# Graph attention with mask and layer norm: one turning for both tiles of a step, with the reciprocals as a 65th block

**Profile.** One profiled execution on the slowest core, in us unless ns is written; L12 is line 12 of the kernel. 1 busy time (PEld: TensorE's weight loads), 2 busy tenths in 40 slices (PEclk: granted clock), 3 DMA queues, 4 the chain that ended last, 5 costly groups with the idle time before them and its releaser, 6 DMA issues.

```text
span 3507.4 us, 108218 instructions
## 1 busy us (share of the span) xinstructions
PE 3310.2 (94%) x45280; PEld 2461.7 (70%) x45280; DVE 2720.6 (78%) x3653; ACT 2052.3 (59%) x3460; POOL 1758.3 (50%) x1401
## 2 busy tenths in 40 slices
PE   8999999999997989999999999999999999999997
PEld 6888888888885666666666666666666666666665
DVE  3333333333334999999999999999999999999996
ACT  1000000000002778888888888888888888888884
POOL 0200000000001457768777687776877778777665
PEclk9999999999998999999999999999999999999999
DMA  5644444444443555656556665565656656566553
GB/s 156 189 120 117 135 125 119 119 140 119 117 136 98 154 149 170 180 172 180 173 170 180 172 181 171 170 182 172 178 173 170 181 173 176 173 168 184 163 143 113
DMA packets 385360, 548.85 MB, mean 156 GB/s; under 512 B 194176, under 2 KB 194176, under 8 KB 384896
## 3 DMA queue, kind: packets, MB, share of 16 engines
q1 hardware_dynamic: 384896, 542.35, 53.7%
HBM read 407.38 MB, written 134.74 MB: 155 GB/s over the span
## 4 chain that ended last, share of the span: by engine, by line
DVE 54%; issue 12%; PE 2%; POOL 1%; ACT 0%; DMA 0%; DVEq 0%; POOLq 0%; ACTq 0%
DVE prob_t L960 23%; DVE prob_first L950 16%; DVE prob_second L950 14%; PE score L744 1%; DVE neg_max L950 1%; DVE inv_t L968 0%; PE mixed L760 0%; PE mixed L776 0%; POOL prob_second L729 0%; ACT prob_first L840 0%; DMA att<-in_L_gnn_Wo_dram 0%; PE score L815 0%; POOL inv_std L727 0%; POOL neg_mean L724 0%; POOL qk_part L685 0%
## 5 line engine op out<-in xcount | busy, mean ns | idle before, releaser
L744 PE MATMUL score<-qk_part 64*128 64x512 f32 x6144 | 857.0, 410 | 161.3 <-DVE neg_max L950 156.5
L760 PE MATMUL mixed<-prob_t,v_block 32*64 32x256 f32 x32768 | 982.4, 379 | 3.1 <-issue 2.4
L760 PEld LDWEIGHTS mixed<-prob_t,v_block 32*64 32x64 f32 x32768 | 711.2, 131 | 239.0 <-issue 134.3
L744 PEld LDWEIGHTS score<-qk_part 64*128 64x128 f32 x6144 | 561.8, 186 | 448.4 <-DVE neg_max L950 287.6
L840 ACT ACTIVATE prob_first<-prob_first,neg_max 128x1024 f32<-128x1024 f32 x512 | 585.6, 1144 | 279.4 <-DVE neg_max L950 277.7
L960 DVE STREAM_TRANSPOSE prob_t<-prob_second 128x1024 f32<-128x1024 f32 x512 | 650.3, 1270 | 0.0
L950 DVE CUSTOM_DVE_ANT_0 prob_second<-score,mask 128x1024 f32<-128x1024 f32 x512 | 639.7, 1249 | 0.0
L960 DVE STREAM_TRANSPOSE prob_t<-prob_first 128x1024 f32<-128x1024 f32 x512 | 631.3, 1233 | 4.4 <-ACT prob_first L840 4.3
L950 DVE CUSTOM_DVE_ANT_0 prob_first<-score,mask 128x1024 f32<-128x1024 f32 x512 | 621.9, 1215 | 9.1 <-PE score L744 9.1
L840 ACT ACTIVATE prob_second<-prob_second,neg_max 128x1024 f32<-128x1024 f32 x512 | 586.3, 1145 | 1.6
L258 ACT ACTIVATE xt_hi<-x_raw 128x2048 fp32r<-128x2048 f32 x32 | 61.3, 1916 | 887.9 <-DMA x_raw<-in_x_t_dram 887.9
(11 more groups left out here) (79 smaller groups left out, 4028.8 us busy)
## 6 DMA issues: line engine op xcount, KB each, us to landing
v_block<-v_all SPq DMA_DIRECT2D x1024, 96.0 KB, 2.4
qk_all<-out_qk SPq DMA_DIRECT2D x256, 256.0 KB, 2.4
adj_in<-in_adj_dram SPq DMA_DIRECT2D x128, 512.0 KB, 5.2
qk_part<-qk_all SPq DMA_DIRECT2D x256, 256.0 KB, 4.0
x_raw<-in_x_t_dram SPq DMA_DIRECT2D x32, 1024.0 KB, 7.4
v_all<-out_v SPq DMA_DIRECT2D x512, 64.0 KB, 1.7
qk_part<-qk_all SPq DMA_DIRECT2D x256, 128.0 KB, 3.1
v_block<-v_all SPq DMA_DIRECT2D x512, 64.0 KB, 2.8
```

Source lines behind the costliest of these rows:

```text
L744: last = nc.tensor.matmul(score[e][:, cols], q_part[rows, u % 2, a, s * P:(s + 1) * P], k_part[rows, u % 2, c, cols], start=n == 0, stop=n ...
L760: last = nc.tensor.matmul(mixed[cols, i, 0:QT * BLK], v_block[rows, 2 * j + odd, :], prob_t[rows, u % 2, 2 * j + odd, :, :, :] .rearrange( ...
```

**Old kernel.**

- median of 3 runs: 3513.09 us (3511.36 to 3514.05)
- profiled execution: its time / its span: 3509.16 / 3507.4 us
- busy over the span: PE / DVE / ACT / POOL: 94% / 78% / 59% / 50%
- 1140 to 3460 us (2320 us): PE / DVE / ACT / POOL busy: 2175.38 / 2314.39 / 1949.16 / 1694.51 us
- granted TensorE clock in that stretch: 1.00
- 3460 to 3507.4 us: PE / DVE / ACT / POOL busy: 31.57 / 18.00 / 10.71 / 23.76 us
- POOL row_inv L641, start (duration), two examples: 2174.57 (1.68), 2210.58 (1.68) us
- DVE inv_t L968, start, the same units: 2178.84, 2215.43 us

**Reference program.**

```python
# x: (16, 1024, 512) fp32, adj: (16, 1024, 1024) int32, 8 heads of 64
q = (x @ Wq + bq).reshape(bs, n, 8, 64)
k = (x @ Wk + bk).reshape(bs, n, 8, 64)
v = (x @ Wv + bv).reshape(bs, n, 8, 64)
logits = jnp.einsum('bqhd,bkhd->bhqk', q, k) / np.sqrt(64)
logits = jnp.where((adj > 0)[:, None, :, :], logits, -1e9)
attn = jax.nn.softmax(logits, axis=-1)
out = jnp.einsum('bhqk,bkhd->bqhd', attn, v).reshape(bs, n, 512)
y = x + jax.nn.relu(out @ Wo + bo)
result = (y - mean(y)) / sqrt(var(y) + 1e-5)      # over the last axis
```

**Patch.** Both tiles of a step stand side by side in one buffer, `prob_all`, with 32 more columns behind them, and one instruction turns both at once. The reciprocals of the previous unit are written into these 32 columns of ring slot 0, and in the first step of a unit the turning takes them along as its 65th block; the separate turning is left only for the last unit of all. The turning stands where the turning of the second tile stood. The turned tiles lie in a new order, tile kind outermost, and TensorE reads them as two runs of 128 elements instead of one of 256. For the last eight tiles of the last batch, VectorE subtracts the mean and scales, one tile later than it takes the statistics, and GpSimd only computes the power.

```diff
         v_block = sb("v_block", [P, FJ, HD], F32)
-        prob_first = sb("prob_first", [P, RING, N], F32)
-        prob_second = sb("prob_second", [P, RING, N], F32)
+        prob_all = sb("prob_all", [P, RING, 2 * N + BLK], F32)
         neg_max = sb("neg_max", [P, RING, 2], F32)
         row_sum = sb("row_sum", [P, 2, QT], F32)
-        row_inv = sb("row_inv", [P, BLK], F32)
-        inv_t = sb("inv_t", [P, BLK], F32)
+        row_inv = prob_all[:, 0, 2 * N:2 * N + BLK]
         inv_b = sb("inv_b", [P, N], F32)
         neg_one = sb("neg_one", [P, QT], F32)
-        prob_t = sb("prob_t", [P, 2, FJ, 2, T, BLK], F32)
+        prob_t = sb("prob_t", [P, 2, 2 * FJ + 1, T, BLK], F32)
         att = sb("att", [P, 2, PAIRS, N], F32)
...
         var_eps = sb("var_eps", [P, 1], F32)
-        neg_mean = sb("neg_mean", [P, 1], F32)
         inv_std = sb("inv_std", [P, 1], F32)
         end_mean_var = sb("end_mean_var", [P, ENDS, 2], F32)
+        end_inv_std = sb("end_inv_std", [P, ENDS], F32)
         qk_flat = qk_part[:, :, :, :].rearrange("p a w n -> p (a w n)")
...
         end_x = mask[:, :, :, :].rearrange("p a q n -> p (a q n)").bitcast(F32).rearrange("p (o n) -> p o n", o=QT)
-        end_z = prob_second[:, :, :].rearrange("p a n -> p (a n)").rearrange("p (o n) -> p o n", o=ENDS)
+        end_z = prob_all[:, 0, 0:ENDS * D].rearrange("p (o n) -> p o n", o=ENDS)
         wo_raw = att[:, 0, 0:2, :].rearrange("p a (g n) -> p (a g) n", g=2)
...
         inverted = sem("inverted")
-        inv_turned = sem("inv_turned")
+        last_inv_turned = sem("last_inv_turned")
         inv_out = sem("inv_out")
...
         def prob(t, e):
-            return (prob_second if e else prob_first)[:, t % RING, :]
+            return prob_all[:, t % RING, e * N:(e + 1) * N]
 
...
             def store_inv(b, u):
-                until(sp, inv_turned, b, UNITS, u + 1)
+                if b == LAST and u == UNITS - 1:
+                    sp.wait_ge(last_inv_turned, 1)
+                else:
+                    until(sp, turned, b, STEPS, (u + 1) * T + 1)
                 until(sp, att_kept, b, PAIRS, u // 2 - PAIRS + 1)
...
                     sp.dma_start(inv_row(b, u)[:, :, i, :].rearrange("o c r -> (o c) r"),
-                                 inv_t[i * BLK:i * BLK + QT, :]).then_inc(inv_out, 16)
+                                 prob_t[i * BLK:i * BLK + QT, (u + 1) % 2, 2 * FJ, 0, :]).then_inc(inv_out, 16)
 
...
             nc.gpsimd.memset(neg_one[:, :], -1.0).then_inc(consts, 1)
-            nc.gpsimd.memset(row_inv[:, :], 1.0).then_inc(consts, 1)
+            nc.gpsimd.memset(row_inv, 1.0).then_inc(consts, 1)
 
...
                 until(pool, exped, b, TILES, 2 * T * (u + 1))
-                until(pool, inv_turned, b, UNITS, u)
-                nc.gpsimd.tensor_tensor(row_inv[:, 0:QT], row_sum[:, u % 2, :], neg_one[:, :], ALU.pow
+                until(pool, turned, b, STEPS, u * T + 1)
+                nc.gpsimd.tensor_tensor(prob_all[:, 0, 2 * N:2 * N + QT], row_sum[:, u % 2, :], neg_one[:, :], ALU.pow
                                         ).then_inc(inverted, 1)
...
                 pool.wait_ge(end_ready, o + 1)
-                pool.wait_ge(end_finished, o)
+                pool.wait_ge(end_std, o)
                 nc.gpsimd.tensor_scalar(var_eps[:, :], end_mean_var[:, o % ENDS, 1:2], LN_EPS, None,
                                         ALU.add).then_inc(end_var, 1)
-                nc.gpsimd.tensor_scalar(neg_mean[:, :], end_mean_var[:, o % ENDS, 0:1], -1.0, None,
-                                        ALU.mult).then_inc(end_var, 1)
-                pool.wait_ge(end_var, 2 * (o + 1))
-                nc.gpsimd.tensor_tensor(inv_std[:, :], var_eps[:, :], half_power[:, :], ALU.pow).then_inc(end_std, 1)
-                pool.wait_ge(end_std, o + 1)
-                nc.gpsimd.tensor_scalar(end_z[:, o % ENDS, :], end_z[:, o % ENDS, :], neg_mean[:, :], inv_std[:, :],
-                                        ALU.add, ALU.mult).then_inc(end_finished, 1)
+                pool.wait_ge(end_var, o + 1)
+                if o >= ENDS:
+                    pool.wait_ge(end_finished, o - ENDS + 1)
+                nc.gpsimd.tensor_tensor(end_inv_std[:, o % ENDS:o % ENDS + 1], var_eps[:, :], half_power[:, :], ALU.pow
+                                        ).then_inc(end_std, 1)
 
...
                 if c == 0:
-                    until(pe, turned, b, TILES, (u + 1) * 2 * T)
+                    until(pe, turned, b, STEPS, (u + 1) * T)
                     until(pe, halves_kept, b, PIECES * UNITS, PIECES * u)
...
                             last = nc.tensor.matmul(mixed[cols, i, 0:QT * BLK], v_block[rows, 2 * j + odd, :],
-                                                    prob_t[rows, u % 2, 2 * j + odd, :, :, :]
-                                                    .rearrange("p e t r -> p (e t r)"),
+                                                    prob_t[rows, u % 2, 0:2 * FJ, :, :]
+                                                    .rearrange("p (e j) t r -> p j e (t r)", e=2)[:, 2 * j + odd],
                                                     start=j == 0, stop=j == PAIRED - 1)
...
                     until(dve, scored, b, STEPS, t + 1)
-                until(dve, turned, b, TILES, 2 * (t - RING) + e + 1)
+                if e == 0:
+                    until(dve, turned, b, STEPS, t - RING + 1)
                 nc.vector.tensor_tensor_reduce(out=prob(t, e), in0=score[e][:, :],
...
 
-            def turn(b, t, e):
-                until(dve, exped, b, TILES, 2 * t + e + 1)
+            def turn(b, t):
+
+
                 u = t // T
-                if t % T == 0 and e == 0:
+                blocks = 2 * FJ
+                if t % T == 0:
                     until(dve, part_mixed, b, UNITS * CHUNKS, (u - 1) * CHUNKS)
-                nc.vector.transpose(prob_t[:, u % 2, :, e, t % T, :],
-                                    prob(t, e).rearrange("p (j c) -> p j c", j=FJ)
+                    if not (b is FIRST and u == 0):
+                        until(dve, inverted, b, UNITS, u)
+                        until(dve, inv_out, b, UNITS * KB * 16, (u - 2) * KB * 16)
+                        blocks += 1
+                until(dve, exped, b, TILES, 2 * t + 2)
+                nc.vector.transpose(prob_t[:, u % 2, 0:blocks, t % T, :],
+                                    prob_all[:, t % RING, 0:blocks * BLK].rearrange("p (j c) -> p j c", j=blocks)
                                     ).then_inc(turned, 1)
 
-            def turn_inv(b, u):
-
-                until(dve, inverted, b, UNITS, u + 1)
-                until(dve, inv_out, b, UNITS * KB * 16, u * KB * 16)
-                nc.vector.transpose(inv_t[:, :], row_inv[:, :]).then_inc(inv_turned, 1)
+            def turn_last_inv():
+                dve.wait_ge(inverted, BATCH * UNITS)
+                dve.wait_ge(inv_out, (BATCH * UNITS - 2) * KB * 16)
+                nc.vector.transpose(prob_t[:, 0, 2 * FJ, 0, :], row_inv).then_inc(last_inv_turned, 1)
 
...
                 if t >= 0 and there(b, t, STEPS):
-                    turn(b, t, 1)
-                if there(b, t + 1, STEPS):
-                    turn(b, t + 1, 0)
-                u = t // T - 1
-                if t % T == 0 and there(b, u, UNITS):
-                    turn_inv(b, u)
+                    turn(b, t)
                 if b == LAST and t == STEPS:
+                    turn_last_inv()
                     for g in range(PAIRS - 1):
...
             dve.wait_ge(end_x_in, QT * 16)
+
+            def end_finish(o):
+                zo = end_z[:, o % ENDS, :]
+                dve.wait_ge(end_std, o + 1)
+                nc.vector.tensor_scalar(zo, zo, end_mean_var[:, o % ENDS, 0:1], end_inv_std[:, o % ENDS:o % ENDS + 1],
+                                        ALU.subtract, ALU.mult).then_inc(end_finished, 1)
+
             for o in range(QT):
...
                 nc.vector.bn_aggr(out=end_mean_var[:, o % ENDS, :], in_=stats[:, :]).then_inc(end_ready, 1)
+                if o:
+                    end_finish(o - 1)
+            end_finish(QT - 1)
 
```

**After the run.** New time over old: 1.024, so slower.

| | before | after |
|---|---|---|
| median | 3513.3 us (6 runs) | 3597.98 us (6 runs, 3594.53 to 3598.45) |
| ratio | 1 | 1.024 (95% interval 1.0227 to 1.0253) |
| profiled execution: span | 3507.4 us | 3596.6 us |
| first to last masking instruction of VectorE | 2344.80 us | 2437.14 us |
| last masking instruction to the end of the span | 60.07 us | 56.98 us |

A forecast was written before the change was run, and what follows sets the result against it. VectorE was taken to set the pace between 1140 and 3460 us. Per step +0.145 - 0.05 - 0.015 = +0.08 us at most, 512 times +41 us, or some 25 us; tail slightly shorter: 3541 us, range 3510 to 3562 us.

The forecast's parts named there:

- the wait: Attention stage, VectorE: the mask of tile t+1 waits for the end of the turning directly before; 0.14 to 0.15 us per step.
- The side and the place: Kernel slower by 0.8%, lost in VectorE's 512 attention steps; slower by over 0.2% had chance 0.74.
- One instruction boundary saved per step: Attention stage, VectorE: the merged turning removes one boundary between instructions, saving 0.05 us per step.
- The reciprocals: Attention stage, VectorE: their own turning becomes 32 columns in one step of four, 0.015 us less per step.
- The last tiles: Tail: GpSimd loses its 0.77 us scaling; about 3 us less, 1 us of it back for the longer last turning.
- the reciprocals might come late: Attention stage: ready 0.3 to 0.9 us before the earlier turning wants them, called a small further risk.
- The other side: Attention stage: mask held up anyway, wait free, 0.065 us a step saved, about 3477 us; faster by over 0.2%: 0.16.

**Why the prediction was wrong: right mechanism, the wait sized at little more than half.**

**Main cause.** VectorE sets the pace in the attention stage (after the change it is busy for 2324 of the 2400 us between 1140 and 3540 us), and the first mask of every step (the instruction that masks the scores of the first tile) now has to wait for the end of the turning (the transposition in blocks of 32x32) directly in front of it on the same engine, as it overwrites what that turning reads. This costs 0.25 us in each of 512 steps. Two pairs of runs show it. With a third ring slot, so that the mask waits for the turning one step before that, the changed kernel (with the low part of Wo left out to make room) takes 3471.39 us instead of 3597.98: 126.6 us, or 0.247 us per step. With the turning cut into its two tiles, it takes 3497.57 us when the first mask waits for the first tile's turning only, and 3625.62 us when it waits for both: 128.05 us, or 0.250 us per step, from that wait alone. The attention stage in the traces has the same: 125.4 and 126.3 us.

**The side and the place were right.** The prediction said that the loss would come from this wait, in every step, in VectorE's order; the attention stage grew by 92.3 us and the rest did not grow.

**The term that failed.** The prediction sized the wait at 0.14 to 0.15 us per step, and so forecast 3541 us, 28 us more than before, where 85 us were measured. It added the overlap of two free neighbours, 0.11 to 0.12 us, to the 0.03 us gap between two dependent instructions of the last tiles. That pair reads SBUF. The mask reads its scores from PSUM, into which TensorE writes them, and starts 0.14 us after the end of what it waits for, 0.152 us in the mean. Two single runs show that this belongs to the mask: with a small addition in SBUF put between, that addition started 0.03 us behind the turning and the mask 0.14 us behind the addition; with the mask made a plain addition of the same operands, the gap was 0.11 us. So most of the gap goes with the operands of the mask. That this is the operand in PSUM, and not the tile of bytes that is added to it, is not shown by a run. Beside the gap, the second mask starts 1.150 us after the first instead of 1.118, a term that the prediction did not have; why a mask behind a gap takes longer is open. In the third-slot run the mask overlaps the turning by 0.068 us in the mean, so the wait is 0.152 + 0.068 + 0.032 = 0.25 us. With 0.25 in place of 0.145 us the prediction's own sum gives 82 us more than before instead of 28. The Trainium skill, page "VectorE: DVE Perf Modes", section "The TRN2 errata", gives VectorE a fixed 58 cycles per instruction from SBUF and 120 from PSUM at 0.96 GHz; an estimate from that is 0.065 us more for a PSUM operand. The traces have 0.08 us (0.11 against 0.03) for the plain addition, which fits the reading by PSUM. The Trainium skill, page "Perfetto Trace Analysis", section "DVE / Act Engine Instruction", lets a record begin when the arithmetic starts, after the first reads; by that, a longer read before the start would show as a gap in front of the record.

**The terms that held.** One instruction boundary saved per step was put at 0.05 us: with the wait gone, one turning for both tiles took 3471.39 us and two turnings 3497.57, 26.2 us or 0.051 us per step, and with the wait kept, one turning took 3597.98 us and two 3625.62, 27.6 us or 0.054 us per step. The reciprocals were put at 0.015 us per step: the kernel with two free turnings has an attention stage 5.8 us shorter than the kernel before in the profiled executions, 0.011 us per step; by the medians it is 15.8 us faster, of which the end gives 5.1 us, which leaves 10.7 us or 0.021 us per step. The forecast lies between the two. The last tiles were put at 2 us: in the changed kernel the end is 3.1 us shorter.

**Risks that did not come.** The prediction feared that the reciprocals might come late. In the changed kernel they were ready 1.2 us or more before the turning that takes them, and the turning had 0.1 us of idle time in all. The other side, that the mask is held up by something else anyway and the wait costs nothing, did not come either: in a step from the middle of the kernel the scores were ready 0.5 us before the turning ended, and all masks together waited only 13.6 us for scores.

**A rule that this case bounds.** The Trainium skill, page "VectorE: DVE Perf Modes", section "Rules for kernel authors", advises to keep the number of operations small rather than that of semaphores, and its section "The DRAIN you can't avoid" has eight copies take the same time with a semaphore after each and with one after the last only. Here an operation fewer gave 0.05 us and a wait on the neighbour cost 0.25 us, five times as much; for this kernel the measurement decides.

**What to carry to other kernels.**

Before two instructions of a saturated engine are merged, write down the engine's order with each instruction's waits, and see whether one now waits for its direct predecessor; here it came from a ring of two whose slot was released late in the step. Where one does, give the ring one more slot, or keep the release one instruction earlier. Here the first turned a loss of 2.4% into a gain of 1.1%, in a kernel that left out the low part of Wo to have room for the slot; the second, with two turnings, gave a gain of 0.4%. Price such a wait from a pair in which the waiting instruction has the same kind of operands, and count the lost overlap, the gap and the slower start.

**What was not expected of the hardware.**

- On VectorE, an instruction that waits for its direct predecessor started 0.03 us after it when it read SBUF alone, 0.11 us when it was a plain addition from PSUM, and 0.14 us when it was the masking instruction from PSUM. Without the wait the start lies 0.07 to 0.12 us before the predecessor's end; a wait for the turning two instructions back changed nothing in that.
- A VectorE addition of 32 columns with two operands in SBUF took 0.19 us at best and 0.76 us in the median, up to 2.25 us, and each of the 301 that took over 0.3 us ended just behind a GpSimd instruction that had started before it. The Trainium skill, page "SBUF — State Buffer", section "SBUF: two separate sides", describes a pair of ports that such an addition and GpSimd hold exclusively, one blocking the other for a whole instruction; the trace agrees. The masks, with one operand in PSUM and one in SBUF, show nothing of the kind (1218 to 1227 ns in the same run).
- In 23 steps of the changed kernel the gap between turning and mask is longer than usual with no late scores: 0.17 us in 15 of them and 0.5 us in 8, instead of 0.14. They make 6.6 us in all, some 3 us more than 23 usual gaps; why is open.
